# Two attention slots instead of three in the last expert tiles

**Profiler page.** The page is one execution under the profiler, slowest core; times in us unless marked ns, Lnnn a source line. Parts: engine busy times, 40 slices in busy tenths (PEclk is TensorE's granted clock), DMA queues, the critical chain, the costliest instruction groups (busy, mean ns, idle before and its releaser), DMA issues.

```text
span 546.2 us, 7964 instructions
## 1 busy us (share of the span) xinstructions
PE 485.7 (89%) x2317; PEld 320.3 (59%) x2317; DVE 291.9 (53%) x915; ACT 184.8 (34%) x432; POOL 147.8 (27%) x170
## 2 busy tenths in 40 slices
PE   2997699999999999999999999999856999789960
PEld 2355367666666666666666666666445445768840
DVE  6957345544445455545545455433299555725535
ACT  1245222223324334334343343344530461114420
POOL 6002132232232223232322222121100002764550
PEclk9979899999999999999999999999868999899995
DMA  9660125144441444144143111100545400341227
GB/s 290 187 184 28 31 89 193 50 148 142 141 132 50 132 140 141 39 143 125 47 140 133 48 33 41 29 22 22 190 138 179 158 0 20 107 95 61 83 82 231
DMA packets 23079, 57.95 MB, mean 106 GB/s; under 512 B 4608, under 2 KB 11136, under 8 KB 22976
## 3 DMA queue, kind: packets, MB, share of 16 engines
q1 hardware_dynamic: 15840, 38.83, 21.9%
q0 software_dynamic: 6720, 18.36, 11.2%
q10 hardware_dynamic: 480, 0.26, 0.2%
HBM read 43.93 MB, written 12.45 MB: 103 GB/s over the span
## 4 chain that ended last, share of the span: by engine, by line
PE 80%; DVE 13%; issue 2%; DMA 2%; ACT 2%; POOL 0%; SPq 0%; DVEq 0%; POOLq 0%; ACTq 0%
PE ps L1250 26%; PE ps L1270 15%; DVE acc L888 4%; PE ps L1261 4%; PE ps L1313 4%; PE ps L1129 4%; PE ps L1284 4%; PE ps L1303 3%; PE ps L1366 3%; PE ps L1237 2%; PE ps L1143 2%; PE ps L1162 2%; PE ps L1177 1%; PE ps L1412 1%; PE ps L1358 1%
## 5 line engine op out<-in xcount | busy, mean ns | idle before, releaser
L1250 PE MATMUL ps<-m0wug,xgT 128*128 x376 | 159.6, 547 | 0.7 <-ACT xgT L573 0.7
L954 DVE CUSTOM_DVE_ANT_0 xT<-ps,mask_qk 128x128 f32<-128x128 f32 (+3 forms) x128 | 62.2, 486 | 84.8 <-PE ps L1284 84.7
L543 POOL DMA_INDIRECT m0y<-vf,m0dest x47 | 49.4, 1051 | 183.4 <-DVE vf L947 183.4
L654 ACT ACTIVATE pT<-ps 128x512 f32<-128x512 f32 (+3 forms) x128 | 56.0, 443 | 121.8 <-PE ps L1303 121.8
L1270 PE MATMUL ps<-m0wd,hT 112*128 x376 | 90.1, 382 | 0.0
L1250 PEld LDWEIGHTS ps<-m0wug,xgT 128*128 128x128 f32 x376 | 65.8, 191 | 39.7 <-issue 39.0
L1270 PEld LDWEIGHTS ps<-m0wd,hT 112*128 112x128 f32 x376 | 68.9, 190 | 13.5 <-issue 5.1
L529 POOL DMA_INDIRECT xg<-m0x,m0ids x47 | 45.7, 972 | 98.7 <-PE ps L1237 57.3
L632 ACT COPY hT<-ps 112x512 f32<-112x512 f32 x47 | 27.5, 586 | 51.1 <-PE ps L1261 50.6
L529 POOL DMA_INDIRECT later<-m1x,m1ids x23 | 21.9, 951 | 80.4 <-DVE m1ids L856 73.7
L947 DVE COPY vf<-ps 128x256 f32<-128x256 f32 x47 | 20.0, 425 | 43.9 <-PE ps L1270 43.9
(11 more groups left out here) (246 smaller groups left out, 663.5 us busy)
## 6 DMA issues: line engine op xcount, KB each, us to landing
m0wug<-in_wug SPq DMA_DIRECT2D x16, 896.0 KB, 4.9
m0wd<-in_wd SPq DMA_DIRECT2D x16, 448.0 KB, 6.5
m0wug<-m0y SPq DMA_DIRECT2D x8, 512.0 KB, 3.7
m0wug<-in_wug SPq DMA_DIRECT2D x1, 2048.0 KB, 9.2
pT<-m1y SPq DMA_DIRECT2D x8, 256.0 KB, 4.5
acc<-in_x SPq DMA_DIRECT2D x2, 512.0 KB, 4.1
m0x<-xn SPq DMA_DIRECT2D x1, 1024.0 KB, 8.5
kup<-ka SPq DMA_DIRECT2D x1, 1024.0 KB, 6.7
```

The costliest lines, as they stand in the source:

```text
L543: pool.indirect_dma_start(out=m.y_dram, out_offset=bass.IndirectOffsetOnAxis(ap=m.dest[:, n:n + 1], axis=0), in_=ysb[:, n % YBUF, :], in_o ...
L654: nc.scalar.activation(pT[:, kb % 2, j, kb * P:S], ps[:, 1 + n % 2, kb * P:S], ACT.Exp).then_inc(p_sb, 1)
L954: nc.vector.tensor_tensor_reduce(xT[:, 0, 0:L], ps[:, 0, 0:L], mask_qk[:, S - L:S], 1.0, NEG, ALU.add, ALU.max, rowmax[:, g, i:i + 1]).the ...
L1250: last = mm_(ps[:, bank, 0:m.H], xgT[:, t % 2, c, :], m.wug[:, bass.ds(slot, 1), c, part, :].rearrange("p a n -> p (a n)"), start=c == 0, ...
```

**Old kernel.**

| what | value |
|---|---|
| device time, median of 3 runs | 548.51 us |
| the profiled execution, and its span in the trace | 548.17 us, 546.2 us |
| TensorE busy in the span | 485.7 us (89%) |
| VectorE, ScalarE busy in the span | 291.9 us, 184.8 us |
| TensorE busy, 340 to 380 us | 40.00 of 40.00 us, granted clock 1.00 |
| TensorE busy, 380 to 400 us | 14.94 of 20.00 us, granted clock 0.88 |
| TensorE busy, 400 to 410 us | 6.77 of 10.00 us, granted clock 0.50 |
| VectorE busy, 400 to 410 us | 9.12 of 10.00 us |

**Computes.**

```python
# layer 0: causal softmax attention, 16 query heads on 4 key/value heads of width 16,
#          and 16 experts, 4 choices a token, hidden width 448
x = x + _L0_attn_ref(xn, ...) + _L0_ffn_ref(xn, ...)
xn = _layernorm(x, axis=-1)
# layer 1: linear attention, and 8 experts, 2 choices a token, hidden width 128, with a shared expert
x = x + _L1_attn_ref(xn, ...) + _L1_ffn_ref(xn, ...)
```

```python
scores = jnp.where(causal, jnp.finfo(scores.dtype).min, einsum('bqkgd,bskd->bkgqs', q, k) * scale)
attn = jax.nn.softmax(scores, axis=-1)
out = jnp.einsum('bkgqs,bskd->bqkgd', attn, v)             # then out @ Wo
h = jax.nn.silu(g) * u                                      # an expert
y = jnp.einsum('neh,ech,ne->nc', h, W_down, dense_w)        # dense_w: 4 weights a token
```

**Modification.** The third slot of a round is left out from round 37 on. That is eleven rounds, 37 to 47, the last of which has only a `down`. 133 slots lie along the tiles, and 43 in the tail. The rule that spreads the adds over the tail is untouched: it starts after the twelfth slot and ends with the last, so the eight tiles of adds now go over 30 slots in place of 19.

```diff
     along = (1, 1, 1, 0)
     taken = 0
     for t in range(m.tiles + 1):
         for n, piece in enumerate((([("gate", t)] if t < m.tiles else []) + ([("rows", t + 1)] if t + 1 < m.tiles else []),
                                    [("up", t), ("hidden", t)] if t < m.tiles else [],
                                    [("down", t - 1)] if t else [],
                                    [("turn", t)] if t < m.tiles else [])):
             items += piece
-            for slot in rest[taken:taken + along[n]]:
+            count = along[n] if n < 2 or t < m.tiles - 10 else 0
+            for slot in rest[taken:taken + count]:
                 items += slot
-            taken += along[n]
+            taken += count
     left = rest[taken:]
     added = 0
     for n, slot in enumerate(left):
         items += slot
         due = max(0, n - 12) * m.NT // (len(left) - 13)
         items += [("add", t) for t in range(added, due)]
         added = max(added, due)
```

**Outcome.** The edit cost 0.65% of the run time.

The changed kernel takes 552.75 us (median of five runs, 550.99 to 553.38) against 548.47 us (five runs, 548.15 to 548.64). The ratio is 1.0065, with a 95% interval of 1.0041 to 1.0089: slower.

The account below looks back on a forecast made before the run. TensorE bounds the kernel up to the last expert tile, then VectorE sets the order. Output 3.0 us late, less 0.8 us of slack, about 2.2, plus new mask waits: 2.5 us slower, 551.0 us, range 548.7 to 553.5.

Parts of the forecast that it names:

- 2.2 us forecast: Tail: projection ending 3.0 us late, less 0.8 us of slack before the last attention add, nets about 2.2 us.
- the tiles end about 4 us earlier: Last expert tiles, TensorE: shedding slots 5 to 15 of attention step 6 starts last scatter and tail some 4 us earlier.
- The 0.1 us for a score matmul: Last expert tiles, TensorE: estimated time of each of the eleven score matmuls shed, part of the about 4 us.
- the tail is slower for each slot: Tail: eleven more slots cost 6.5 to 8.5 us, so the last probabilities come some 3 us late.
- the last attention output comes 3.0 us late: Tail, VectorE: five tiles of adds ahead instead of three, two behind the last mask; output at 405.5 against 402.48 us.
- the spread of the adds is not itself the cost: Tail: adds over 30 slots instead of 19 are not late; tile 0 added near 392 us, against 395.81.
- 0.8 us of slack before the last attention add: After the projection: slack of the last attention add at 418.00 us, taken off the 3.0 us lateness.
- The 14.7 us up to the end of the projection: Last attention output to projection end: 14.7 us at a half-speed clock, so the end is near 420.2 instead of 417.20.
- nothing else changes the time, beyond 0.3 us for new waits: Tail: only a little is added for new waits of masks behind adds, bringing about 2.2 us to 2.5 us slower.
- The way in which the kernel would have become faster: Tail: slots at 0.55 us, full clock through turn and projection, 14.7 us shrinking by 4; 546.5 us; faster by over 0.2%: 0.13.

**Why the prediction was right.**

The forecast was 551.0 us (548.7 to 553.5), slower with a chance of 0.75. The time is 552.75 us, 4.28 us above the kernel before, where 2.5 us were forecast. The direction and the way through the tail were right. The size was right for the tail alone (2.2 us forecast, 1.95 us measured); the total lies in the range because the range was wide enough for some 2 us that the forecast had no term for.

**The main cause.** The eleven attention slots cost 7.0 us in the tail (381.30 to 388.29 us), and taking them out of the last expert tiles let the tail begin only 4.5 us earlier, counted from the first expert tile. The 2.5 us between the two, and 0.5 us by which the sixteen slots behind them took longer, make the last score matmul 2.99 us late. Of this 1.95 us reach the second layer norm.

Along the tiles a slot costs TensorE little but its own work: between 340 and 380 us TensorE was busy for all 40.00 us of the kernel before. In the tail each block of four slots is a chain: score matmul on TensorE, exponential on ScalarE, mask on VectorE, then on TensorE the sum with the values, which holds up the scores behind it. Three pairs of kernels, each without and with the moved slots and with the adds beside the same slots, test this. The first has two PSUM banks for the scores, the second four in the tail, the third four banks and the sums issued one to two slots later, so that the mask is mostly done when TensorE comes to them:

| us | two banks | four banks | four banks, later sums |
|---|---|---|---|
| the tail begins earlier by | 4.58 | 4.60 | 4.55 |
| the eleven slots in the tail take | 6.99 | 6.98 | 5.67 |
| the sixteen slots of step 7, without and with | 12.02, 12.76 | 10.29, 10.85 | 7.04, 6.79 |
| gap at the second layer norm | 2.81 | 2.95 | 0.89 |
| gap of the medians | 3.84 | 2.92 | 2.49 |
| gap of the fastest runs | 3.22 | 3.33 | 0.31 |

All but the last two rows are from one trace of each kernel. The later sums took 1.3 us off the eleven slots, so the wait before the sums is shown to make that part of their price. The 1.1 us that are left above the 4.55 us were not taken apart. The median of the third pair does not follow its traces: seven of the ten runs with the moved slots are some 2.3 us slower than the traced one, and none of the seven was traced.

**Step by step.**

- That the tiles end about 4 us earlier, by durations on TensorE at full load: the last scatter is issued 4.26 us earlier, and the tail begins 4.51 us earlier. Right. The 0.1 us for a score matmul had no row behind it; two of 384 columns that waited for nothing started 0.17 us apart (388.24 and 388.41 us, in the kernel with four banks and no moved slots), while two of the three value sums are shorter than the 0.99 us that all were counted at.
- That the tail is slower for each slot, at 6.5 to 8.5 us for eleven, and the last probability some 3 us late: 7.0 us, and 2.99 us late. Right. The forecast took the rate from the old tail and named only VectorE as what TensorE waits for there. In the changed kernel, from 378 to 402 us, TensorE waited 2.3 us for ScalarE's exponentials and 1.0 us for VectorE's masks.
- That the last attention output comes 3.0 us late, because five tiles of adds instead of three stand ahead of it and two of them fall behind the last mask: it came 2.57 us late, but not for the adds. Two tiles of adds, 4.19 us, stand between the last mask and the last output in both kernels (from 398.37 and from 402.25 us), and the two that came ahead of it lie before the last mask. The output is late because the last probability is. So the size was right and the reason wrong. With the fourth and fifth tile of adds put behind the output, it waited for TensorE alone and came 1.36 us sooner against the first tile, and the layer norm 0.72 us sooner; the kernel took 551.28 us.
- That the spread of the adds is not itself the cost, since the first add comes sooner: right. With the slots moved and the adds beside their old slots, the kernel took 552.22 us. In its trace the layer norm came 0.86 us later still, which the medians do not show.
- That 0.8 us of slack before the last attention add pays a part, net 2.2 us: right. The projection by Wo ended 2.61 us late and the slack shrank from 0.80 to 0.13 us; the layer norm came 1.95 us late. The 14.7 us up to the end of the projection were not all at the half clock, as the forecast has it: in the kernel before the clock was granted at 0.50 until 412 us and at 0.91 from 412 to 414, and in full from there. The 14.7 us were repeated (14.76) because the changed kernel had the same course, about 4 us later.
- That nothing else changes the time, beyond 0.3 us for new waits: this is the term that was mis-sized. The span of the traced execution grew by 4.2 us, 2.25 us more than the tail's 1.95. Of these, 1.31 us arose before the first tile, where the clock was granted at 0.50 from 52 to 54 us instead of 1.00 (1.09 us of it in the sixteen matmuls of that stretch). It is no certain cost of the change: in a kernel without the moved slots (four banks for the scores, else as before) the first tile started at 60.23 us, and in one with them at 58.66 us. Another 0.47 us came from a longer half clock in the layer norm's turn and the routing, and 0.61 us at the end of the kernel, where 0.60 us of wait for results coming back from DRAM had come in; the stretch between took 0.14 us less. Whether the change makes any of these more frequent stays open.

**Rivals.** A lower clock does not make the eleven moved slots dear: in the changed kernel it was granted in full while they ran. The window of that stretch, 381.30 to 388.30 us (columns as in the windows above):

```profile
381.30:388.30 7.00, 5.71 (x42) 2.72 (x40) 2.59 (x8) 3.40 (x10) 0.96 (x1) 1.00 0.38 130
```

TensorE counts as busy for 5.71 of the 7.00 us there, since a lone matmul counts with its whole latency: a score matmul of 384 columns counts 0.34 us, also where the next one starts 0.17 us after it. For a single bf16 matmul at full clock the Trainium skill, "TensorE: Matmul & The Clock Gate", section "Single matmul latency", gives (398 + N) / 2.4 ns, which is an estimate of 0.33 us for 384 columns. The score matmuls here have fp32r operands, and their 0.34 us in the trace agrees with it.

A lower clock does take part in the slots behind them. With four banks the sixteen slots of step 7 ran at full clock without the moved slots, and with them at 0.65 and 0.50 from 390 to 394 us. That is where they lost 0.57 us: up to the turn of group 6's output they took 5.66 us instead of 5.09. In the third pair the clock was full in step 7 of both kernels. So some 0.6 us of the 2.95 us gap are the clock's; whether the moved slots bring it down is not shown.

The way in which the kernel would have become faster, the slots at 0.55 us each and a full clock through the projection, did not come about: the slots took 7.0 / 11 = 0.64 us each, and the clock was 0.50 from 400 to 410 us.

**What to carry to other kernels.**

Filler work between the tiles of a bound engine cost that engine little more than its own work here; the same work alone in a tail also costs waits in its chain of dependences, across all the engines that it visits. Before moving work into a tail, take its price from the elapsed time of such work there, not from its busy time, and see which wait an in-order engine stands in: here more buffers alone only turned a wait for exponentials into a wait for masks, and issuing the dependent sum one or two slots later removed most of it. An extra load counts against a change only where the kernel before does not carry it too: the adds that held up the last output stood there in both. Count times of two traces from a common event ahead of the change, or a difference of a microsecond from elsewhere will be booked to it.

**What the runs showed of the hardware.**

The first expert tile starts early or late, with and without the moved slots: at 58.70, 58.55 and 58.66 us in three traces, and at 60.01, 60.64, 59.90, 60.23 and 60.60 us in five. From 53 to 54 us the clock was granted at 0.50 in each of the five late traces and at 1.00 in each of the three early ones. The half clock is not all of it: where the tile starts at 60.60 us, the stretch had begun at 51.93 us instead of 50.86, ahead of the fall of the clock. The kernel before had 548.15 to 548.64 us in the first five runs and 547.55 to 550.94 us in 31, at mean granted clocks of 0.943 to 0.959, the slowest eleven at 0.943 to 0.952. The Trainium skill, "TensorE: Matmul & The Clock Gate", section "What's actually happening", calls the number of matmuls that run at the lower clock run-variable, by the phase at the kernel's start. These traces agree in that such a stretch comes in some executions and not in others, here in the middle of the run-up and worth 1.09 us in the changed kernel's trace. A change worth 2 us in its own stretch can so be measured as 4.
